# Attention scores from full-height products: q high over low in one tile, k laid twice by DMA

## What was changed

The second projections of q and k now write their high and low parts side by side into `plain` (a ring of four units, reused) and, for the later units of k, `k_plain`. SyncE lays them out from there by DMA from SBUF to SBUF: for each head, q's 64 high rows over its 64 low rows in one column block of `q_both`; and k's high and low blocks twice, once in the lower and once in the upper 64 rows, in `twice_a`, `twice_b`, `twice_c`. A score step is then, for each of its two heads, two matmuls of 128 rows: by k high, and by k low; low by low is computed as well. ScalarE waits until a slot of `plain` has been laid before it writes it again; TensorE waits for the layout at the first step of a pair. The semaphore `score_done` now counts heads, not steps. `o_hi` and `o_lo` alternate in blocks of 384 columns.

```diff
+        o_at = z1b + ACTS * 4
+        o_hi = sb("o_hi", 2 * ACTS - N, F32R, o_at)
+        o_lo = sb("o_lo", 2 * ACTS - N, F32R, o_at + N * 4)
+        twice_a = sb("twice_a", ACTS, F32R, o_at)
+        twice_c = sb("twice_c", ACTS, F32R, o_at + ACTS * 4)
...
-        t2_hi = sb("t2_hi", 2 * ACTS, F32R, z2)
-        t2_lo = sb("t2_lo", 2 * ACTS, F32R, z2 + 2 * ACTS * 4)
+        q_both = sb("q_both", 2 * ACTS, F32R, z2)
+        twice_b = sb("twice_b", ACTS, F32R, z2 + 2 * ACTS * 4)
+        k_plain = sb("k_plain", ACTS, F32R, z2 + 3 * ACTS * 4)
...
+        plain = sb("plain", ACTS, F32R, z3 + ACTS * 4)
...
+        def plain_at(u):
+
+            tile, at = (plain, u % RING) if u < KT + RING else (k_plain, u - KT - RING)
+            return tile, 2 * at * N
...
+        def twice_at(p):
+
+            return (twice_a, twice_b, twice_c, twice_b)[p // 2], p % 2 * 4 * N
...
-            with sp.Fori(4, U_WO // RING + 1) as i:
-                for j in range(RING):
-                    load(i * RING + j, j)
-
-            sp.wait_ge(score_done, PAIRED)
+            def lay_q(u):
+
+                tile, at = plain_at(u)
+                for e in range(2):
+                    for low in range(2):
+                        sp.dma_start(q_both[low * DH:(low + 1) * DH, (2 * u + e) * N:(2 * u + e + 1) * N].bitcast(F32),
+                                     tile[e * DH:(e + 1) * DH, at + low * N:at + (low + 1) * N].bitcast(F32)
+                                     ).then_inc(laid[u % RING], 16)
+
+            def lay_k(p, signal):
+
+                tile, at = plain_at(KT + p)
+                twice, to = twice_at(p)
+                for e in range(2):
+                    for half in range(2):
+                        sp.dma_start(twice[half * DH:(half + 1) * DH, to + 2 * e * N:to + 2 * (e + 1) * N].bitcast(F32),
+                                     tile[e * DH:(e + 1) * DH, at:at + 2 * N].bitcast(F32)).then_inc(signal, 16)
+
+            for u in range(4 * RING, U_F2 + KT):
+                load(u, u % RING)
+            for u in range(2 * KT):
+                if u < KT or 2 <= u - KT < RING:
+                    sp.wait_ge(f_lo, U_F2 + u + 1 + RING)
+                    if u < KT:
+                        lay_q(u)
+                    else:
+                        lay_k(u - KT, laid[u % RING])
+                if u == 2 * KT - 1:
+                    sp.wait_ge(unit_done, U_V2)
+                    lay_k(0, laid[0])
+                    lay_k(1, laid[1])
+                load(U_F2 + KT + u, u % RING)
+            for j in range(RING):
+                load(U_WO + j, j)
+            sp.wait_ge(unit_done, U_WO)
+            lay_k(4, laid_late[0])
+            lay_k(5, laid_late[1])
+            sp.wait_ge(score_done, 2 * 4 * NT)
+            lay_k(6, laid_late[2])
+            lay_k(7, laid_late[3])
+
+            sp.wait_ge(score_done, 2 * PAIRED)
...
+                    if RING <= u < KT + RING:
+                        act.wait_ge(laid[u % RING], 64 * (u // RING))
+                    a.activation(plain_part(u, 0), bank[j % RING][:, 0:N], ACT.Identity,
...
             def logits(g):
 
-                v.wait_ge(score_done, g + 1)
                 for e in range(2):
                     n = 2 * g + e
+                    v.wait_ge(score_done, n + 1)
...
             next_lo(U_V2 + RING + 3)
+            for j in range(RING):
+                v.wait_ge(laid[j], 64 * 3)
             take_v_lo(0)
...
-                sq = slice(p * N + t * P, p * N + (t + 1) * P)
-                sk = slice(ACTS + p * N, ACTS + (p + 1) * N)
-                for n, (l, r) in enumerate(((t2_hi, t2_hi), (t2_hi, t2_lo), (t2_lo, t2_hi))):
-                    for e in range(2):
-                        q = slice(DH * e, DH * (e + 1))
-                        last = mm(score_bank(g, e)[:, 0:N], l[q, sq], r[q, sk], start=n == 0, stop=n == 2)
-                last.then_inc(score_done, 1)
+                if t == 0:
+                    pe.wait_ge(*((laid[p], 64 * 3) if p < RING else (laid_late[p - RING], 64)))
+                twice, at = twice_at(p)
+                for e in range(2):
+                    q = (2 * p + e) * N + t * P
+                    for low in range(2):
+                        k = at + (2 * e + low) * N
+                        last = mm(score_bank(g, e)[:, 0:N], q_both[:, q:q + P], twice[:, k:k + N],
+                                  start=low == 0, stop=low == 1)
+                    last.then_inc(score_done, 1)
```

More of the change, by code:

```diff
@@ L142, in build @@
         pt_lo = sb("pt_lo", 2 * NT * N, F32R, z1 + 6 * NT * N * 4)
-        o_hi = sb("o_hi", ACTS, F32R, z1b + ACTS * 4)
-        o_lo = sb("o_lo", ACTS, F32R, z1b + 2 * ACTS * 4)
+        o_at = z1b + ACTS * 4
[3 more added lines that the diff above has]
+        twice_c = sb("twice_c", ACTS, F32R, o_at + ACTS * 4)
         a_cnt = sb("a_cnt", R * NT * N, F32, z1)
@@ L271, in build @@
         v_ready = sem("v_ready")
+        laid = [sem(f"laid{j}") for j in range(RING)]
+        laid_late = [sem(f"laid_late{j}") for j in range(RING)]
         score_done = sem("score_done")
@@ L380, in score_bank, with plain_part, o_col @@
             return bank[(2 if g < NARROW or g % 2 else 0) + e]
+        def plain_at(u):
+            tile, at = (plain, u % RING) if u < KT + RING else (k_plain, u - KT - RING)
+            return tile, 2 * at * N
+        def plain_part(u, low):
+            tile, at = plain_at(u)
+            return tile[:, at + low * N:at + (low + 1) * N]
+        def twice_at(p):
+            return (twice_a, twice_b, twice_c, twice_b)[p // 2], p % 2 * 4 * N
+        def o_col(k):
+            return 2 * k * N
         def logit_slot(n):
@@ L712, in _ @@
                     act.wait_ge(unit_done, u + U_F2 + 1)
-                    a.activation(t2_hi[:, u * N:(u + 1) * N], bank[j % RING][:, 0:N], ACT.Identity,
+                    if RING <= u < KT + RING:
+                        act.wait_ge(laid[u % RING], 64 * (u // RING))
+                    a.activation(plain_part(u, 0), bank[j % RING][:, 0:N], ACT.Identity,
                                  bias=bias_col[:, u + U_F2:u + U_F2 + 1]).then_inc(f_hi, 1)
@@ L742, in take_o @@
                 act.wait_ge(pv_done, 2 * NT * (p + 1))
-                a.activation(o_hi[:, p * N:(p + 1) * N], bank[7][:, 0:N], ACT.Identity,
+                a.activation(o_hi[:, o_col(p):o_col(p) + N], bank[7][:, 0:N], ACT.Identity,
                              bias=bias_col[:, 5 * KT + p:5 * KT + p + 1]).then_inc(o_hi_made, 1)
@@ L953, in take_tile @@
                 else:
-                    hi, lo = (t2[:, (u - U_F2) * N:(u - U_F2 + 1) * N] for t2 in (t2_hi, t2_lo))
+                    hi, lo = (plain_part(u - U_F2, low) for low in range(2))
                 d.scalar_tensor_tensor(lo, bank[u % RING][:, 0:N], bias_col[:, u:u + 1], hi,
@@ L1055, in take_o_lo @@
                 v.wait_ge(o_hi_made, p + 1)
-                s = slice(p * N, (p + 1) * N)
+                s = slice(o_col(p), o_col(p) + N)
                 d.scalar_tensor_tensor(o_lo[:, s], bank[7][:, 0:N], bias_col[:, 5 * KT + p:5 * KT + p + 1],
@@ L1414, in _ @@
                     pe.wait_ge(lo_split, U_WO + k + 1)
-                    n_tile(k * UNIT, o_hi, o_lo, k * N, 0, k == 0, False)
+                    n_tile(k * UNIT, o_hi, o_lo, o_col(k), 0, k == 0, False)
                 if g - TURN < PAIRED:
@@ L1420, in _ @@
                 if 0 <= k < 4:
-                    n_tile(k * UNIT, o_hi, o_lo, k * N, 1, k == 0, False)
+                    n_tile(k * UNIT, o_hi, o_lo, o_col(k), 1, k == 0, False)
                 if g >= WEIGH:
@@ L1425, in _ @@
             for k in range(4):
-                n_tile(k * UNIT, o_hi, o_lo, k * N, 2, k == 0, False).then_inc(unit_done, 1)
+                n_tile(k * UNIT, o_hi, o_lo, o_col(k), 2, k == 0, False).then_inc(unit_done, 1)
             for k in range(4, KT - WO_LAST):
                 pe.wait_ge(o_ready, k + 1)
-                n_unit(U_WO + k, o_hi, o_lo, k, False, False)
+                n_unit(U_WO + k, o_hi, o_lo, 2 * k, False, False)
             pe.wait_ge(o_ready, H // 2)
@@ L1443, in _ @@
                         pe.wait_ge(lo_split, U_WO + k + 1)
-                    last = n_tile(k % RING * UNIT, o_hi, o_lo, k * N, t, False, k == KT - 1)
+                    last = n_tile(k % RING * UNIT, o_hi, o_lo, o_col(k), t, False, k == KT - 1)
                     if t == NT - 1:
```

## What the kernel has to compute

```python
q = x @ wq.T + bq; k = x @ wk.T + bk; v = x @ wv.T + bv
q2 = (q @ wiq.T + biq).reshape(N, H, D).transpose(1, 0, 2)   # N 384, H 16, D 64
k2 = (k @ wik.T + bik).reshape(N, H, D).transpose(1, 0, 2)
v2 = (v @ wiv.T + biv).reshape(N, H, D).transpose(1, 0, 2)
scores = jnp.einsum('hnd,hmd->hnm', q2, k2) * scale + mask[None]
attn = softmax(scores)
out = einsum('hnm,hmd->hnd', attn, v2).reshape(N, 1024) @ wo.T + bo
x = layernorm(x + out)
...   # a relational graph layer of 8 relations, a gate, and a second layernorm
```

## Where the time went without the edit

| | us |
|---|---|
| median of 3 runs | 758.54 |
| lowest and highest | 757.8, 759.69 |
| profiled execution, its own time | 756.71 |
| profiled execution, span of the trace | 755.0 |
| TensorE busy with matmuls | 741.2 (98%) |
| VectorE busy | 382.6 (51%) |
| ScalarE busy | 296.8 (39%) |
| GpSimd busy | 397.4 (53%) |

### Profiler output for the unedited kernel

The page is one execution under the profiler, slowest core; times in us unless marked ns, Lnnn a source line. Parts: engine busy times, 40 slices in busy tenths (PEclk is TensorE's granted clock), DMA queues, the critical chain, the costliest instruction groups (busy, mean ns, idle before and its releaser), DMA issues.

```text
span 755.0 us, 10566 instructions
## 1 busy us (share of the span) xinstructions
PE 741.2 (98%) x3740; PEld 645.2 (85%) x3740; DVE 382.6 (51%) x810; ACT 296.8 (39%) x469; POOL 397.4 (53%) x265
## 2 busy tenths in 40 slices
PE   8999999999999999999999999999999999999994
PEld 6999999998777788888888888888888888888883
DVE  6699995446379938642242423241332423232975
ACT  5573333334469833643233233232232332324312
POOL 2046887874677833364454444544544544445941
PEclk9999999999999999999999999999999999999998
DMA  8974444546210345843233233232232232224302
GB/s 320 416 310 124 138 137 144 136 116 202 57 1 1 87 138 158 343 141 113 89 107 111 85 109 110 84 111 107 87 111 95 100 111 89 106 83 168 112 28 84
DMA packets 36055, 97.58 MB, mean 129 GB/s; under 512 B 12150, under 2 KB 13943, under 8 KB 35510
## 3 DMA queue, kind: packets, MB, share of 16 engines
q1 hardware_dynamic: 26064, 92.42, 34.0%
q0 software_dynamic: 9616, 4.61, 4.4%
q10 hardware_dynamic: 342, 0.13, 0.1%
HBM read 89.59 MB, written 7.55 MB: 129 GB/s over the span
## 4 chain that ended last, share of the span: by engine, by line
PE 97%; DMA 1%; DVE 1%; issue 0%; SPq 0%; ACT 0%; POOLq 0%; POOL 0%; DVEq 0%
PE bank L1246 27%; PE bank L1248 27%; PE bank L1247 27%; PE bank L1502 5%; PE bank L1499 4%; PE bank L1330 2%; PE bank L1344 2%; PE bank L1268 2%; DMA raw<-weights 1%; PE bank L1463 1%; PE bank L1562 0%; PE bank L1436 0%; SPq L417 0%; ACT w_hi L631 0%; DVE logit_b L1037 0%
## 5 line engine op out<-in xcount | busy, mean ns | idle before, releaser
L500 POOL TENSOR_TENSOR w_lo<-raw,w_hi 128x1024 fp32r<-128x1024 f32 x84 | 208.8, 2488 | 213.7 <-ACT w_hi L646 181.9
L646 ACT ACTIVATE w_hi<-raw 128x1024 fp32r<-128x1024 f32 x100 | 105.8, 1058 | 202.9 <-PE bank L1248 197.1
L1248 PE MATMUL bank<-w_hi,mean_lo 128*128 128x512 f32 x378 | 148.3, 392 | 0.0
L1247 PE MATMUL bank<-w_lo,mean_hi 128*128 128x512 f32 x378 | 148.2, 392 | 0.0
L1246 PE MATMUL bank<-w_hi,mean_hi 128*128 128x512 f32 x378 | 147.0, 389 | 0.0
L1186 DVE TENSOR_TENSOR bank<-bank,rcount 128x384 f32<-128x384 f32 x64 | 36.3, 566 | 199.0 <-PE bank L1502 198.7
L550 POOL DMA_INDIRECT count_table<-found,place_at x51 | 86.1, 1688 | 46.9 <-DMA count_table<-found,place_at 39.3
L1248 PEld LDWEIGHTS bank<-w_hi,mean_lo 128*128 128x128 f32 x378 | 70.9, 188 | 14.9
L1247 PEld LDWEIGHTS bank<-w_lo,mean_hi 128*128 128x128 f32 x378 | 70.9, 188 | 13.7
L1246 PEld LDWEIGHTS bank<-w_hi,mean_hi 128*128 128x128 f32 x378 | 71.0, 188 | 13.4
L899 DVE TENSOR_TENSOR w_lo<-raw,w_hi 128x1024 fp32r<-128x1024 f32 x51 | 62.4, 1224 | 16.1 <-ACT w_hi L646 7.8
(11 more groups left out here) (217 smaller groups left out, 1403.8 us busy)
## 6 DMA issues: line engine op xcount, KB each, us to landing
raw<-weights SPq DMA_DIRECT2D x137, 512.0 KB, 3.2
count_table<-nothing SPq DMA_DIRECT2D x8, 576.0 KB, 14.2
a_hi<-count_table SPq DMA_DIRECT2D x1, 4608.0 KB, 14.4
ahead<-weights SPq DMA_DIRECT2D x4, 512.0 KB, 15.2
keys_b<-key_row POOLq DMA_DIRECT2D x1, 1728.0 KB, 15.7
raw<-weights SPq DMA_DIRECT2D x6, 256.0 KB, 8.3
keys_a<-key_row POOLq DMA_DIRECT2D x1, 1536.0 KB, 11.1
x<-x_nat SPq DMA_DIRECT2D x1, 1536.0 KB, 7.3
```

Source lines behind the costliest of these rows:

```text
L500: g.tensor_tensor(w_lo[:, s], raw[:, s], w_hi[:, s], ALU.subtract).then_inc(lo_split, 1)
L646: a.activation(w_hi[:, s], raw[:, s], ACT.Copy).then_inc(hi_split, 1)
L1247: mm(dst, l_hi, r_lo, start=False, stop=False)
L1248: return mm(dst, l_lo, r_hi, start=False, stop=stop)
```

## Expected

The prediction took TensorE as the limit around the scores, with VectorE close behind in the paired stage. Savings of 1.2 us between tiles of V and 2.1 us in the paired stage made 3.3 us less: 755.2 us, range 753.0 to 758.4.

## Timing with the edit

Slower: a run takes 1.6% more time than it did.

The changed kernel takes 771.38 us (median of 6 runs, 770.21 to 773.09) against 759.19 us for the kernel before beside it (6 runs, 757.8 to 759.79): a ratio of 1.0162, 95% interval 1.0146 to 1.0177. It is 12.2 us slower. The profiled execution took 772.61 us, with a span of 770.9 us; the traces differ by 15.9 us of span, as the profiled execution of before was one of its short ones and that of after one of its long ones.

What follows compares the result with a forecast made beforehand.

Steps and rivals of the forecast that it cites:

- Four full products are cheaper than three pairs of half height by 0.20 us a step: Score step on TensorE: four 384-column products estimated at 0.70 us against 0.90 before, saving 4.8 us over 24 steps.
- The rival that the prediction priced: Score steps: gaps belong to operand and bank changes and stay; 0.17 us more a step, 762.6 us; slower given 0.11.
- Six steps between tiles of V give 1.2 us: Stage of V's products: six of the 24 score steps, each 0.20 us shorter on TensorE, give 1.2 us.
- Of 3.6 us in the paired stage 2.1 are kept: Paired stage, eighteen steps: saving 0.20 us each would bring TensorE to VectorE's pace, so only 2.1 of 3.6 us count.
- VectorE at 2.42 us a step: Paired stage: VectorE busy 43.50 of 47 us, taken as 2.42 us a step against TensorE's 2.61.
- The copies and their waits have slack: DMA copies of q and k start about 7 us or more before use; DMA engines busy 0.10 of the paired stage.
- The 3.3 us it counted as gain: Whole kernel: 1.2 us between tiles of V plus 2.1 us in the paired stage.
- if TensorE stays the limit: Condition on the score steps' saving of 0.20 us each, 4.8 us over 24: TensorE carries nearly the whole chain of waits.

## Looking back

### Why the prediction was wrong

**The main cause.** The copies share the DMA engines with GpSimd's chain of scatters, and that chain was the hidden second limit of this kernel. Each scatter waits for the one before it to land; with the copies on the same engines these waits grew from 39.3 to 59.1 us. In the traced execution of the change the loads of the mask were issued 3.9 us later (the first at 173.92 us instead of 169.99), into the stretch in which the copies of the first two units of k run, where the DMA engines were busy 0.99 of the time. Mask and copies both landed at about 185.3 us; TensorE waited 3.0 us for the copies and 2.4 us for the first logits, later 4.8 us for probabilities that GpSimd scales between its scatters, and at the end 1.9 us for a normalized row that GpSimd's last scatters had held up; after the longer waits it ran for some us at the lower clock. What shows the cause is two pairs of kernels: with the scatters of counts the change costs 12.2 us (759.2 to 771.4); with these scatters left out of both kernels it gains 1.4 us (755.4 to 754.0). With the new products but no copies the time stayed where it was (759.6 against 758.8).

One link is weaker than the rest: when the mask's loads are issued differs between executions. In a trace of the new products without any copy the second load was issued at 173.41 us, against 170.57 in the kernel before and 174.50 with the change; in one with all copies, of which TensorE did not read those of the first two units of k, at 171.84. So it is not shown how much of the 3.9 us the copies caused. Two other figures go with the copies. The waits for scatters of counts are 39.3 and 43.6 us in the two traces without copies, and 49.5 to 59.1 in the four that have all or most of them. And the second load of the mask took 10.9 and 9.1 us to land in the two traces in which it was issued at the same time as the copies of the first two units of k, 6.3 to 6.9 in the other four. What each group of copies costs stays open: without the eight copies of the first two units of k 768.2 us stayed, without the 32 copies of q 770.1.

Leaving the scatters out frees both GpSimd's queue and some of the DMA engines' time, so the runs show that the scatters and the copies cost only together, and the traces show the chain; how much of the delay is bytes and how much the number of packets was not tried.

**"Four full products are cheaper than three pairs of half height by 0.20 us a step": right.** The step fell from 0.90 to 0.71 us, and the slow starts of its neighbours went (0.32 and 0.33 us back to 0.23 and 0.24). The Trainium skill, TensorEngine Tiling (Array Packing), section Key Properties, says that changing the tiling mode drains TensorE; in the trace of before the starts at the two changes between 128 and 64 rows are slow (0.32 against 0.23 us, 0.27 against 0.17), which agrees with that, and they are quick when every product has 128 rows. The start after each change is slow as well (0.27 against 0.17, 0.33 against 0.23); what makes it so no run took apart. The rival that the prediction priced, that these gaps would stay (762.6 us), did not come true.

**"Six steps between tiles of V give 1.2 us": nearly right where nothing else waits.** Without the scatters of counts the stage of the products of V took 37.4 us with the change and 38.3 without, 0.9 us less.

**"Of 3.6 us in the paired stage 2.1 are kept": too much.** Without the scatters the paired loop took 47.8 us against 48.6, 0.8 us less. Its inner turns are paced by ScalarE and VectorE together. ScalarE's splits of weights mark every third turn; in the kernel before:

```profile
224.90 1.05 ACT L615 ACTIVATE w_hi<-raw 128x1024 fp32r<-128x1024 f32 x1
232.89 1.04 ACT L615 ACTIVATE w_hi<-raw 128x1024 fp32r<-128x1024 f32 x1
240.89 1.06 ACT L615 ACTIVATE w_hi<-raw 128x1024 fp32r<-128x1024 f32 x1
248.89 1.04 ACT L615 ACTIVATE w_hi<-raw 128x1024 fp32r<-128x1024 f32 x1
```

and in the changed kernel:

```profile
239.00 1.05 ACT L677 ACTIVATE w_hi<-raw 128x1024 fp32r<-128x1024 f32 x1
246.99 1.05 ACT L677 ACTIVATE w_hi<-raw 128x1024 fp32r<-128x1024 f32 x1
254.96 1.05 ACT L677 ACTIVATE w_hi<-raw 128x1024 fp32r<-128x1024 f32 x1
262.94 1.05 ACT L677 ACTIVATE w_hi<-raw 128x1024 fp32r<-128x1024 f32 x1
```

Both go by 8.0 us for three turns, although TensorE has 0.6 us less to do in them. In the 24 us (nine turns) between the first and the last of these marks TensorE waits 1.5 us for VectorE's low parts after the change, 0.5 at a time, and never before it. In those of before VectorE is busy 22.8 and ScalarE 22.6, 2.54 and 2.51 us of a turn of 2.67. The prediction had VectorE at 2.42 us a step, as it divided the 43.5 of 47 us of a window by the 18 steps of a loop that takes 48.7; that looked like more room than the loop has.

**"The copies and their waits have slack": the step that failed.** Two things were missed. The slack was counted from when a copy may start to when it is read, as if it ran alone. The lead of about 7 us was there: the eight copies of the first two units of k may start at 174.1 us, and TensorE was ready to read the first at 182.3. But they are issued one after another within 5.9 us, meet the mask, and landed at 185.3. And the share of the DMA engines was read from the paired stage, 0.10, where 16 of the 64 copies run; in the stages where the other 48 run it was already 0.48 to 0.57 in the trace of before, with a chain on GpSimd in it whose every link waits for a landing. The Trainium skill, DMA: Bandwidth & Descriptors, section Queues, rings and completion order, says that each DMA engine goes round its queues packet by packet; queues of different issuers would then delay one another here. This case agrees as far as it goes: with SyncE's copies beside them the waits for GpSimd's scatters were 49.5 to 59.1 us in four traces, against 39.3 and 43.6 in two without.

**The forecast of 755.2 us** was wrong in sign through that one step. The 3.3 us it counted as gain, "if TensorE stays the limit", shrink to 1.4 us even with GpSimd relieved, mostly through the paired stage. With GpSimd's scatters in place that condition fails even without a copy, and the gain is not there at all: the new products without copies took 759.6 us against 758.8, and in the one trace of them, from one of the longer executions (761.7 us), TensorE waits 1.8 us for logits, 1.4 for probabilities and 1.8 for a normalized row.

### What to carry to other kernels

Before adding transfers, list every chain that uses the DMA engines in the same stretch, above all a serial one in which each transfer waits for the last to land: here the waits of such a chain grew by 19.8 us with the copies beside it, and what matters is how much slack there is at the links that others wait for (here the mask, loaded a few us ahead of its first use, and the probabilities). An engine that never shows in TensorE's waits can still be a few us from doing so; take its next deadline from the timeline, not from its busy share. And a saving on the leading engine is worth only what the others' rhythm leaves: a mark that repeated every 8.0 us in the loop, before and after, with VectorE and ScalarE each busy over 22 of 24 us, was the sign that TensorE alone does not set the pace.

### What the runs showed of the hardware

Going over to products of 64 rows and back cost about 0.1 us at each of four starts in the kernel before (0.32 against 0.23, 0.27 against 0.17 twice, 0.33 against 0.23), 0.4 us in each step of 0.90, so that four products of 128 rows took less time (0.71 us) than three pairs of 64 rows side by side. A copy of 192 KB between parts of SBUF took SyncE 0.62 us to issue in the median, one after another (eight took 5.9 us). A load of 576 KB from HBM (the late mask) took 6.0 to 6.9 us to land in six traces, and 10.9 and 9.1 us in the two in which eight such copies were being issued at the same time. After TensorE had waited 3.0 us, its 512-column products came 0.43 us apart instead of 0.23 for about 3 us, at a granted clock of 0.50.
